# Three second-layer weight loads move from SyncE's queue to GpSimd's, and SyncE's other loads are reordered

## The chip, the cores and the metric

The kernel runs as one program on the eight cores of a Trainium2 chip, each on its own share of the queries, with no exchange between cores. The metric is the device time of the slowest core in microseconds. Each core has five engines with instruction streams of their own: TensorE (matrix products), VectorE, ScalarE, GpSimd (elementwise work) and SyncE, which here only issues transfers. An engine works through its stream in order; engines wait for each other, and for transfers, on semaphores. Transfers are issued into a queue by the engine that asks for them. In the rows, PE is TensorE's products, PEld its weight loads, DVE is VectorE, ACT ScalarE, POOL GpSimd, and SPq SyncE's issues.

## What is computed

One block over 2048 tokens of width 128, in float32: a layer norm, attention with 16 heads and a bias by relative position, and a mixture of 8 experts (top 2 by a softmax gate) whose output passes through silu and multiplies the attention's.

```python
xn = layernorm(x)
s = attention(xn, Wq, Wk, Wv, Wo, rel_bias_emb)      # 16 heads of 64, bias by bucketed distance
logits = xn @ Wr + br
gates = softmax over the two largest logits, 0 elsewhere
h = relu(einsum('td,edh->teh', xn, W1) + b1)          # 8 experts, 128 -> 512
y = einsum('teh,eho->teo', h, W2) + b2                # 512 -> 128
out = einsum('te,teo->to', gates, y)
return x + s * silu(out)
```

## The kernel before

Each core owns 256 queries (two tiles of 128) and computes with all 2048 keys. The program is one hand-written stream per engine. A first stretch, some 70 us long, prepares everything: it normalises the tokens, turns and multiplies weights (the keys' and queries' weights into a form that works on tokens directly, the values' with the output weights into `B`), makes the queries and the first keys, and runs nearly all of the experts. Then comes the attention loop, 8 pairs of heads by 8 steps over the keys: scores into `ST` (L605, L610), exponentials on ScalarE (L855), a split into a high and a low part (L862, L418), products with the tokens into `CT` (L631).

Most products are made of two parts in a reduced float32 (a high part rounded by ScalarE, a low part as the difference, by GpSimd or VectorE), so an expert's first layer `W1` is split after its load: `high_w` on ScalarE (L793), then `low_w` on GpSimd (L387) or VectorE (L980), which raises `w1_split`. The second layer `W2` is used as it is loaded. `W1` and `W2` have three places each (`WR = 3`): expert e uses place e % 3, so a fourth load of either waits until the first expert is through with its place.

The order of the first stretch is written out by hand, in one table per engine, as words like `down.0`, kind and number. The words that matter here:

- TensorE (`TENSOR_ORDER`, L83): `up.e` is an expert's first layer (L439 to L441, 12 products); `down.e` its second (`down`, L547; 16 products at L554 that accumulate into `YB`), which waits for `W2` of that expert; `a.i` turns weights of queries and keys, `x.c` a quarter of the tokens, `k.i` makes keys, `b.i` the product of values' and output weights, `m.i` the maxima for the first pair of heads. The order around the first second layer is `q.0 x.0 down.0 up.1 a.2 a.3 x.1 x.2 k.0 up.2 q.1 b.0 m.0 k.1 x.3 up.3 k.2 k.3 m.1 down.1`.
- ScalarE (`SCALAR_ORDER`, L87): `w.e` is `high_w`, and stands in line with what ScalarE does for the keys (`k.i`, L782) and the tokens (`x.c`, L786): `... q.1 b.0 b.1 w.4 k.1 xh.0 x.3 hidden.2 k.2 k.3 ...`.
- GpSimd (`POOL_ORDER`, L97): `w_low.e` is `low_w`; `norm.c` scales a quarter of the tokens (L381); `marks.0` is `lift` (L395 to L407), five small operations of which the later ones wait for the ones before; `v.0` is `free_values` (L370), which waits for the values' and the output weights.
- SyncE (`LOAD_ORDER`, L101): each word is a load. `w1.e` and `w2.e` are the experts' weights, 256 KB each; `q`, `k`, `v`, `o` the attention's weights, 512 KB each; `x.0`, `x.1` the tokens; `store` writes the bias by distance to memory, and `tables.p` (three transfers) reads it back for pair p in the form the loop adds. Some words wait before they issue: `store` for ScalarE's two pieces of the bias, `w1.3` and later for `w1_split` of three experts earlier, `o` for the queries' weights to be turned, `w2.3` and later for `down` of three experts earlier, `tables.0` for the store. Everything behind such a word waits with it.

A load of SyncE goes into its place when its word's turn comes:

```python
def load_second_layer(e):
    if e >= WR:
        sp.wait_ge(y_ready, share("down", e - WR) + 1)
    sp.dma_start(W2[:, e % WR, :, :], w2[:, e, :, :]).then_inc(w_in[e % WR], 16)
```

The functions that the change touches, and what calls them:

Of the kernel before, what the change touches and what calls it, by code (L numbers as in the profile page):

```python
# [56 lines left out]
WR = 3  # L57
# [10 lines left out]
def jobs(text):  # L68

    return [(job.split(".")[0], int(job.split(".")[1])) for job in text.split()]  # L70
# [26 lines left out]
POOL_ORDER = jobs(  # L97
    "w_low.0 norm.1 w_low.1 norm.2 marks.0 w_low.2 v.0 w_low.5 w_low.6 w_low.7 xh_low.2 xh_low.3")
SCALAR_LOADS = jobs(
    "ident.0 diffs.0 b1.0 emb.0")  # L100
LOAD_ORDER = jobs(  # L101
    "x_own.0 router.0 x.0 w1.0 router_bias.0 b2.0 x.1 q.0 far.0 w1.1 store.0 w1.2 k.0 w2.0 w1.3 o.0 v.0 tables.0 "
    "w2.1 tables.1 w2.2 w1.4 w2.3 w1.5 w2.4 w2.5 w2.6 w1.6 w2.7 w1.7 tables.2 row.0")

TENSOR_STEPS = [[jobs(slot) for slot in step.split("|")] for step in (
    "||max.0", "max.1|keys_first.1|keys_second.1 max.2", "||max.3", "max.4||max.5",
# [47 lines left out]
def raw(ap):  # L154

    return ap.bitcast(F32)


def build(nc, x, x_own_d, wqT, wkT, wvT, wo, emb, wr, br, w1, b1, w2, b2, diffs, far_rows, ident_c, out):
    vec = nc.dram_tensor("bias_by_distance", [H, VEC], F32, kind="Internal").ap()  # L160
    with ExitStack() as ctx:
        t_ = lambda name, shape, dt=F32: ctx.enter_context(nc.sbuf_tensor(name, shape, dt))
        s_ = lambda name: ctx.enter_context(nc.semaphore(name))
# [14 lines left out]
        xe, x_own, xq = t_("xe", [P, NT, D]), t_("x_own", [P, QT, D]), t_("xq", [P, QT, D])  # L178
# [13 lines left out]
        far = t_("far", [P, STEPS, H])  # L192
# [3 lines left out]
        W1, W2 = t_("W1", [P, WR, FF]), t_("W2", [P, WR, NJ, D])  # L196
# [18 lines left out]
        far_h, far_l, marks = t_("far_h", [P, STEPS, H], F32R), t_("far_l", [P, STEPS, H]), t_("marks", [P, 3])  # L215
# [15 lines left out]
        rest_in = [s_(f"rest_in{i}") for i in range(2)]  # L231
        q_in, k_in, vo_in, route_in, br_in, b1_in, b2_in = (s_(n) for n in ("q_in", "k_in", "vo_in", "route_in", "br_in", "b1_in", "b2_in"))
        w1_in, w_in = [s_(f"w1_in{i}") for i in range(WR)], [s_(f"w_in{i}") for i in range(WR)]
        vec_out, out_done = s_("vec_out"), s_("out_done")
        tab_in = [s_(f"tab_in{i}") for i in range(TR)]

# [31 lines left out]
        def wait_both(engine, pair, count):  # L268


            for r in range(2):
                engine.wait_ge(pair[r], count)
# [16 lines left out]
        with nc.Block() as block:  # L289
# [68 lines left out]
            @block.gpsimd  # L358
            def _(pool):

                nc.gpsimd.memset(raw(MR[:, :, :]), 1.0).then_inc(m_ready, 1)
                nc.gpsimd.memset(raw(QZ), 0.0).then_inc(m_ready, 1)
                nc.gpsimd.memset(raw(xh[:, :, 0:1]), 1.0).then_inc(ones_ready, 1)
                nc.gpsimd.memset(raw(xl[:, :, 0:1]), 0.0).then_inc(ones_ready, 1)
                nc.gpsimd.memset(B[:, :, :, D:D + 1], 0.0).then_inc(pchain, 1)
                pool.wait_ge(pchain, 1)
                nc.gpsimd.memset(B[0:1, :, :, D:D + 1], 1.0).then_inc(b_col, 1)


                def free_values():  # L370
                    pool.wait_ge(vo_in, 32)
                    nc.gpsimd.tensor_copy(v0[:, :], WV[:, :, 0]).then_inc(pchain, 1)
                    pool.wait_ge(pchain, 2)
                    nc.gpsimd.tensor_tensor(WV[:, :, :], WV[:, :, :], v0[:, :].unsqueeze(2).to_broadcast([P, NPAIR, D]),
                                            ALU.subtract).then_inc(wv_ready, 1)

                def normalise(c):

                    pool.wait_ge(scale_ready, c // 2 + 1)
                    for t in range(c * TC, (c + 1) * TC):  # L380
                        last = nc.gpsimd.tensor_scalar(xe[:, t, :], xe[:, t, :], mv[:, t, 0:1], rs[:, t:t + 1], ALU.subtract,  # L381
                                                       ALU.mult)
                    last.then_inc(xe_ready[c], 1)

                def low_w(e):
                    pool.wait_ge(w1_high, e + 1)
                    nc.gpsimd.tensor_tensor(W1l[:, e % 2, :], W1[:, e % WR, :], raw(W1h[:, e % 2, :]), ALU.subtract).then_inc(w1_split[e], 1)  # L387

                def low_tokens(c):

                    ts = slice(c * TC, (c + 1) * TC)
                    pool.wait_ge(xh_ready, c + 1)
                    nc.gpsimd.tensor_tensor(xl[:, ts, 1:], xe[:, ts, 1:], raw(xh[:, ts, 1:]), ALU.subtract).then_inc(xparts, 1)

                def lift():  # L395


                    pool.wait_ge(far_in, 16)
                    pool.wait_ge(ident_in, 16)
                    nc.gpsimd.tensor_copy(far_h[:, :, :], far[:, :, :]).then_inc(far_chain, 1)  # L400
                    nc.gpsimd.tensor_tensor(marks[:, :], ident[:, 0:3 * ONE:ONE], ident[:, DK:DK + 3 * ONE:ONE], ALU.add).then_inc(far_chain, 1)
                    pool.wait_ge(far_chain, 2)
                    nc.gpsimd.tensor_tensor(far_l[:, :, :], far[:, :, :], raw(far_h[:, :, :]), ALU.subtract).then_inc(far_chain, 1)
                    pool.wait_ge(far_chain, 3)
                    nc.gpsimd.tensor_scalar(far_l[:, :, :], far_l[:, :, :], marks[:, 2:3], marks[:, 1:2], ALU.mult, ALU.add).then_inc(far_chain, 1)
                    pool.wait_ge(far_chain, 4)
                    nc.gpsimd.tensor_scalar(far_h[:, :, :], raw(far_h[:, :, :]), marks[:, 0:1], None, ALU.mult).then_inc(far_chain, 1)  # L407
                setup = {"norm": normalise, "marks": lambda i: lift(), "v": lambda i: free_values(), "w_low": low_w, "xh_low": low_tokens}
                for kind, i in POOL_ORDER:
                    setup[kind](i)  # L410

                for n in range(NSTEP):
                    for h in range(2 if n < LAST_PAIR else 1):
                        if h == 0:
                            pool.wait_ge(hi_done, n + 1)
                            if n >= RS:
                                wait_both(pool, pv_done, n - RS + 1)
                        nc.gpsimd.tensor_tensor(PL[:, n % RS, :, h, :], PR[:, n % RP, :, h, :], raw(PH[:, n % RS, :, h, :]),  # L418
                                                ALU.subtract).then_inc(lo_done, 1)

                pool.wait_ge(acc_ready, 1)
                nc.gpsimd.tensor_tensor(acc[:, 0, :], acc[:, 0, :], y[:, 0, :], ALU.mult).then_inc(pchain, 1)
                pool.wait_ge(pchain, 3)
                nc.gpsimd.tensor_tensor(y[:, 0, :], acc[:, 0, :], x_own[:, 0, :], ALU.add).then_inc(res_ready[0], 1)

            @block.tensor
            def _(pe):
# [31 lines left out]
                def own_tokens():  # L459

                    pe.wait_ge(ident_in, 16)
                    pe.wait_ge(xq_ready, 1)
                    bank = small_bank(("xq", 0))
                    for t in range(QT):
                        last = nc.tensor.transpose(bank[:, t * P:(t + 1) * P], xq[:, t, :], ident[:, :])
                    last.then_inc(xqT_ready, 1)
# [73 lines left out]
                def share_place(*job):  # L540

                    if share(*job):
                        pe.wait_ge(y_read, share(*job))
                    else:
                        pe.wait_ge(lg_read, 1)

                def down(e):  # L547
                    share_place("down", e)
                    pe.wait_ge(w_in[e % WR], 16 * (e // WR + 1))
                    for t in range(QT):  # L550
                        for j in range(NJ):
                            if t == 0:
                                pe.wait_ge(h_ready, e * NJ + j + 1)
                            last = nc.tensor.matmul(YB[:, t * D:(t + 1) * D], hT[:, e % 2, j, t * P:(t + 1) * P],  # L554
                                                    W2[:, e % WR, j, :], start=j == 0, stop=j == NJ - 1)
                    last.then_inc(y_ready, 1)
# [17 lines left out]
                def second_bias():  # L574
# [4 lines left out]
                    for t in range(QT):  # L579
                        last = nc.tensor.matmul(YB[:, t * D:(t + 1) * D], gT[:, t * P:(t + 1) * P], b2_s[:, :], start=True, stop=True)  # L580
                    last.then_inc(y_ready, 1)

                setup = {"warm": constant_products, "u": bias_by_distance, "xq": lambda i: own_tokens(), "a": turn_weights, "k": first_keys, "b": values_by_output,
                         "route": lambda i: route(), "q": queries, "x": tokens, "up": up, "down": down, "m": first_maxima,
                         "gt": lambda i: turn_gates(), "bias2": lambda i: second_bias()}
                for kind, i in TENSOR_ORDER:
# [715 lines left out]
```

## Time and profile before

| | |
|---|---|
| median of 3 runs | 284.63 us (284.57 to 285.34) |
| the profiled execution's own time | 283.83 us |
| its span, slowest core (core 3) | 282.0 us |
| spans of the eight cores | 273.6 to 282.0 us |
| TensorE busy on core 3 | 254.0 us, 90% |
| VectorE, ScalarE, GpSimd busy | 192.9, 188.4, 176.1 us |
| moved by transfers | 12.99 MB, 12.31 of them issued by SyncE |

The profile is of one execution. A core's span is from its first to its last instruction; times in rows are us from its start unless they say ns. A row of the timeline has the start, the duration, the engine, the line, the operation, what it writes and reads, how many instructions are merged, and in brackets how long the engine had been idle just before and what ended that. A busy share counts matrix and elementwise work, not waits and not the issue of transfers. TensorE's granted clock is given as a share of full speed.

### The profile page before, as it was taken

Reading aid. Unit: us, or ns where it says so; the run is one execution under the profiler, and the core shown is the slowest. Engines: PE = TensorE matmul, PEld = TensorE weight load, DVE = VectorE, ACT = ScalarE, POOL = GpSimd, SP = SyncE. Lnnn points to the kernel's source line nnn. Section 1 sums busy time; section 2 is a strip of 40 time slices with the busy share of each in tenths; the row PEclk is TensorE's granted clock in tenths of the full one; section 3 lists DMA queues with packets and bytes.
Section 4 is the critical chain, followed back from the end, with each engine's and each line's share of the span. In section 5 each row is a group of like instructions: output and inputs, shape, how many; then the busy total and the mean of one; then the engine's idle time right before and its main releaser. Section 6 shows DMA issues by size and latency. Waiting matters only on the chain.

```text
span 282.0 us, 6250 instructions; the slowest of 8 cores (273.6 to 282.0 us)
## 1 busy us (share of the span) xinstructions
PE 254.0 (90%) x2422; PEld 214.7 (76%) x2422; DVE 192.9 (68%) x371; ACT 188.4 (67%) x234; POOL 176.1 (62%) x155
## 2 busy tenths in 40 slices
PE   1977928999889999999999999999999999999992
PEld 0177727998667887987898799889878987977871
DVE  3489816799589188747946892896579288814884
ACT  2278624648386786878677767767786776879740
POOL 2059400115268977786797779778867877795441
PEclk9999986999999999999999999999999999999997
DMA  5767940252003000300200030003000000000000
GB/s 132 210 209 189 169 147 20 75 140 74 0 3 82 3 1 2 84 0 3 79 6 0 2 85 0 2 17 68 2 0 3 0 2 2 2 3 0 2 0 19
DMA packets 17548, 12.99 MB, mean 46 GB/s; under 512 B 10040, under 2 KB 14912, under 8 KB 17520
## 3 DMA queue, kind: packets, MB, share of 16 engines
q1 hardware_dynamic: 14688, 12.31, 17.3%
q10 hardware_dynamic: 2832, 0.29, 0.9%
q8 instruction: 19, 0.31, 0.4%
q14 instruction: 9, 0.07, 0.1%
HBM read 12.38 MB, written 0.20 MB: 45 GB/s over the span
## 4 chain that ended last, share of the span: by engine, by line
PE 67%; DVE 13%; DMA 8%; SPq 4%; issue 3%; ACT 3%; DVEq 0%; ACTq 0%
PE CT L631 24%; PE ST L605 14%; PE DB L677 7%; PE DB L660 5%; DMA W<-in_w 5%; PE ST L610 4%; PE CT L554 4%; DMA PR<-in_wqT 3%; PE DB L695 3%; DVE mx L1098 3%; DVE W1S L1142 2%; DVE PL L1184 2%; ACT PR L855 1%; DVE K L1142 1%; SPq L346 1%
## 5 line engine op out<-in xcount | busy, mean ns | idle before, releaser
L418 POOL TENSOR_TENSOR PL<-PR,PH 128x512 fp32r<-128x512 f32 x120 | 153.3, 1301 | 50.2 <-ACT PH L862 50.0
L855 ACT ACTIVATE PR<-ST 128x1024 f32<-128x1024 f32 x64 | 65.8, 1028 | 42.9 <-DVE ST L1127 28.2
L1098 DVE TENSOR_REDUCE mx<-DB 128x4 f32<-128x1024 f32 x56 | 67.8, 1222 | 8.4 <-PE DB L660 7.2
L862 ACT ACTIVATE PH<-PR 128x1024 fp32r<-128x1024 f32 x64 | 67.8, 1060 | 6.0
L631 PE MATMUL CT<-PH,xh 64*128 64x512 f32 x256 | 53.4, 396 | 1.0 <-DVE PL L1184 0.6
L631 PE MATMUL CT<-PH,xl 64*128 64x512 f32 x256 | 52.5, 389 | 0.0
L631 PE MATMUL CT<-PL,xh 64*128 64x512 f32 x256 | 52.4, 388 | 0.0
L605 PE MATMUL ST<-Qh,K 64*128 64x256 f32 x384 | 41.0, 286 | 2.2 <-DVE K L1005 1.1
L605 PEld LDWEIGHTS ST<-Qh,K 64*128 64x128 f32 x384 | 32.9, 184 | 9.1 <-ACT PR L855 6.1
L387 POOL TENSOR_TENSOR W1S<-W,W1S 128x512 fp32r<-128x512 f32 x6 | 7.8, 1293 | 45.2 <-ACT W1S L793 45.2
L1127 DVE TENSOR_TENSOR ST<-ST,edge 128x180 f32<-128x180 f32 x16 | 5.6, 350 | 40.2 <-PE ST L610 40.2
L631 PEld LDWEIGHTS CT<-PH,xh 64*128 64x128 f32 x256 | 26.3, 184 | 3.9 <-POOL PL L418 1.0
L631 PEld LDWEIGHTS CT<-PH,xl 64*128 64x128 f32 x256 | 26.3, 184 | 3.2
L631 PEld LDWEIGHTS CT<-PL,xh 64*128 64x128 f32 x256 | 26.4, 185 | 3.1
L610 PE MATMUL ST<-MR,LIFT 64*128 64x512 f32 x128 | 26.1, 391 | 0.0
L605 PE MATMUL ST<-Ql,K 64*128 64x256 f32 x192 | 19.7, 277 | 0.0
L660 PE MATMUL DB<-K,Qh 64*128 64x512 f32 x80 | 16.8, 410 | 2.2 <-DVE W1S L1142 1.4
L554 PEld LDWEIGHTS CT<-W,hT 128*128 128x128 f32 x128 | 16.1, 200 | 1.3 <-issue 0.7
L554 PE MATMUL CT<-W,hT 128*128 128x128 f32 x128 | 16.6, 285 | 0.1
L605 PEld LDWEIGHTS ST<-Ql,K 64*128 64x128 f32 x192 | 15.2, 185 | 0.0
L605 PE MATMUL ST<-Qh,W1S 64*128 64x256 f32 x128 | 13.6, 280 | 0.0
L610 PEld LDWEIGHTS ST<-MR,LIFT 64*128 64x128 f32 x128 | 12.9, 185 | 0.1
(196 smaller groups left out, 422.8 us busy)
## 6 DMA issues: line engine op xcount, KB each, us to landing
W<-in_w SPq DMA_DIRECT2D x16, 256.0 KB, 5.7
tab<-bias_by_distance SPq DMA_DIRECT2D x8, 384.0 KB, 3.2
edge<-bias_by_distance SPq DMA_DIRECT2D x16, 90.0 KB, 3.5
xe<-in_x SPq DMA_DIRECT2D x2, 512.0 KB, 9.4
PR<-in_wqT SPq DMA_DIRECT2D x1, 512.0 KB, 9.0
PR<-in_wkT SPq DMA_DIRECT2D x1, 512.0 KB, 5.5
PR<-in_wo SPq DMA_DIRECT2D x1, 512.0 KB, 4.9
PR<-in_wvT SPq DMA_DIRECT2D x1, 512.0 KB, 6.4
```

What stands on the lines that cost most here:

```text
L418: nc.gpsimd.tensor_tensor(PL[:, n % RS, :, h, :], PR[:, n % RP, :, h, :], raw(PH[:, n % RS, :, h, :]), ALU.subtract).then_inc(lo_done, 1)
L554: last = nc.tensor.matmul(YB[:, t * D:(t + 1) * D], hT[:, e % 2, j, t * P:(t + 1) * P], W2[:, e % WR, j, :], start=j == 0, stop=j == NJ - 1)
L605: nc.tensor.matmul(ST[:, r * CH + i * NQ:r * CH + (i + 1) * NQ], keys[lane(r), tile], qs[lane(r), g, :], start=k == i == 0, stop=False, sk ...
L610: nc.tensor.matmul(ST[:, r * CH:(r + 1) * CH], LIFT[lane(r), s, g:g + 1].to_broadcast([DK, P]), MR[lane(r), g % 2, :].unsqueeze(1).to_broa ...
L631: last = nc.tensor.matmul(CT[:, r * CH:(r + 1) * CH], tokens_[lane(r), t, :], ps_[lane(r), :], start=t == k == 0, stop=t == NT - 1 and k == 2)
L660: nc.tensor.matmul(place[:, r * CH:(r + 1) * CH], Qh[lane(r), g + 1, t * P:(t + 1) * P], keys[lane(r), c % 2 * CH:(c % 2 + 1) * CH], start ...
L677: last = nc.tensor.matmul(place[:, c * CH:(c + 1) * CH], wk[lane(r), pair, :], xs[lane(r), cs], start=k == 0 and not second, stop=k == 2 a ...
L695: last = nc.tensor.matmul(place[:, t * CH + h * (D + 1):t * CH + (h + 1) * (D + 1)], ctx_s[lane(r), q0:q0 + P], B[lane(r), g - 1, h, :], s ...
L855: nc.scalar.activation(PR[:, n % RP, :, :, :].rearrange("p i h q -> p h i q"), ST[:, :].rearrange("p (h i q) -> p h i q", i=2, h=2), ACT.E ...
L862: nc.scalar.activation(PH[:, n % RS, :, :, :], PR[:, n % RP, :, :, :], ACT.Copy).then_inc(hi_done, 1)
L1098: nc.vector.reduce_max(mx[:, :, t, 2 * c:2 * c + 2], place_of("max", j, g)[:, :].rearrange("p (h s k) -> p h s k", h=2, s=2), AX).then_inc ...
L1142: nc.vector.tensor_tensor(lo, place_of("keys_first", half, g)[:, :], raw(hi), ALU.subtract).then_inc(kl_saved, 2)
```

## The change

In `LOAD_ORDER`, `w2.0`, `w2.1` and `w2.2` are gone. The store of the bias goes behind `w1.2` and `k.0`, `v.0` ahead of `o.0`, `w1.4` up from behind `w2.2` to right behind `o.0`, `w1.5` behind `tables.0`, and `tables.1` behind `w2.3`. In `POOL_ORDER`, `w2.0` stands behind `marks.0`, `w2.1` and `w2.2` behind `v.0`; a new function on GpSimd issues them, each with a semaphore of its own (`w_early`), and `down` waits for that for the first three experts. The count on `w_in` for the later ones is one load lower. Nothing is computed in another way, and the orders of TensorE, ScalarE and VectorE are untouched.

```diff
--- before.py
+++ after.py
@@ -95,12 +95,12 @@
     "sum.4 m_max.10 q_low.2 m_max.11 sum.5 m_max.12 m_max.13 q_low.3 m_max.14 m_max.15 combine.0 xh_low.1 k_low.4 "
     "k_low.5 sum.6")
 POOL_ORDER = jobs(
-    "w_low.0 norm.1 w_low.1 norm.2 marks.0 w_low.2 v.0 w_low.5 w_low.6 w_low.7 xh_low.2 xh_low.3")
+    "w_low.0 norm.1 w_low.1 norm.2 marks.0 w2.0 w_low.2 v.0 w2.1 w2.2 w_low.5 w_low.6 w_low.7 xh_low.2 xh_low.3")
 SCALAR_LOADS = jobs(
     "ident.0 diffs.0 b1.0 emb.0")
 LOAD_ORDER = jobs(
-    "x_own.0 router.0 x.0 w1.0 router_bias.0 b2.0 x.1 q.0 far.0 w1.1 store.0 w1.2 k.0 w2.0 w1.3 o.0 v.0 tables.0 "
-    "w2.1 tables.1 w2.2 w1.4 w2.3 w1.5 w2.4 w2.5 w2.6 w1.6 w2.7 w1.7 tables.2 row.0")
+    "x_own.0 router.0 x.0 w1.0 router_bias.0 b2.0 x.1 q.0 far.0 w1.1 w1.2 k.0 store.0 w1.3 v.0 o.0 w1.4 "
+    "tables.0 w1.5 w2.3 tables.1 w2.4 w2.5 w2.6 w1.6 w2.7 w1.7 tables.2 row.0")
 
 TENSOR_STEPS = [[jobs(slot) for slot in step.split("|")] for step in (
     "||max.0", "max.1|keys_first.1|keys_second.1 max.2", "||max.3", "max.4||max.5",
@@ -231,6 +231,7 @@
         rest_in = [s_(f"rest_in{i}") for i in range(2)]
         q_in, k_in, vo_in, route_in, br_in, b1_in, b2_in = (s_(n) for n in ("q_in", "k_in", "vo_in", "route_in", "br_in", "b1_in", "b2_in"))
         w1_in, w_in = [s_(f"w1_in{i}") for i in range(WR)], [s_(f"w_in{i}") for i in range(WR)]
+        w_early = [s_(f"w_early{i}") for i in range(WR)]
         vec_out, out_done = s_("vec_out"), s_("out_done")
         tab_in = [s_(f"tab_in{i}") for i in range(TR)]
 
@@ -405,7 +406,13 @@
                     nc.gpsimd.tensor_scalar(far_l[:, :, :], far_l[:, :, :], marks[:, 2:3], marks[:, 1:2], ALU.mult, ALU.add).then_inc(far_chain, 1)
                     pool.wait_ge(far_chain, 4)
                     nc.gpsimd.tensor_scalar(far_h[:, :, :], raw(far_h[:, :, :]), marks[:, 0:1], None, ALU.mult).then_inc(far_chain, 1)
-                setup = {"norm": normalise, "marks": lambda i: lift(), "v": lambda i: free_values(), "w_low": low_w, "xh_low": low_tokens}
+                def load_second_layer(e):
+
+
+                    nc.gpsimd.dma_start(W2[:, e, :, :], w2[:, e, :, :]).then_inc(w_early[e], 16)
+
+                setup = {"norm": normalise, "marks": lambda i: lift(), "v": lambda i: free_values(), "w_low": low_w, "xh_low": low_tokens,
+                         "w2": load_second_layer}
                 for kind, i in POOL_ORDER:
                     setup[kind](i)
 
@@ -546,7 +553,10 @@
 
                 def down(e):
                     share_place("down", e)
-                    pe.wait_ge(w_in[e % WR], 16 * (e // WR + 1))
+                    if e < WR:
+                        pe.wait_ge(w_early[e], 16)
+                    else:
+                        pe.wait_ge(w_in[e % WR], 16 * (e // WR))
                     for t in range(QT):
                         for j in range(NJ):
                             if t == 0:
```

On SyncE, from the load of the second expert's first layer on, before (W1 and W2 are the experts' layers, PR the place of the attention's weights, tab and edge a pair's tables):

```order
L296 DMA W1<-in_w1 128x512
L322 DMA bias_by_distance<-tab 16x1024
L296 DMA W1<-in_w1 128x512
L346 DMA PR<-in_wkT 128x1024
L302 DMA W2<-in_w2 128x512
L296 DMA W1<-in_w1 128x512
L328 DMA PR<-in_wo 128x1024
L346 DMA PR<-in_wvT 128x1024
L308 DMA tab<-bias_by_distance 128x2x384
L311 DMA edge<-bias_by_distance 128x2x90 x2
L302 DMA W2<-in_w2 128x512
```

and behind these rows the second table, w2.2 and only then w1.4. After, from the same load on:

```order
L297 DMA W1<-in_w1 128x512 x2
L347 DMA PR<-in_wkT 128x1024
L323 DMA bias_by_distance<-tab 16x1024
L297 DMA W1<-in_w1 128x512
L347 DMA PR<-in_wvT 128x1024
L329 DMA PR<-in_wo 128x1024
L297 DMA W1<-in_w1 128x512
L309 DMA tab<-bias_by_distance 128x2x384
L312 DMA edge<-bias_by_distance 128x2x90 x2
L297 DMA W1<-in_w1 128x512
L303 DMA W2<-in_w2 128x512
```

The fifth expert's first layer is the seventh row here, and the first load of W2 that is left is w2.3, in the last row.

On GpSimd, from the second round of token scaling (L381) to the splits of later experts, before:

```order
L381 TENSOR_SCALAR xe<-xe,mv,rs 128x128 x4
L400 CAST far_h<-far 128x128
L401 TENSOR_TENSOR marks<-ident 128x3
L403 TENSOR_TENSOR far_l<-far,far_h 128x128
L405 TENSOR_SCALAR far_l<-far_l,marks 128x128
L407 TENSOR_SCALAR far_h<-far_h,marks 128x128
L387 TENSOR_TENSOR W1S<-W1,W1S 128x512
L372 COPY v0<-PR 128x8
L374 TENSOR_TENSOR PR<-PR,v0 128x1024
L387 TENSOR_TENSOR W1S<-W1,W1S 128x512 x3
```

After:

```order
L382 TENSOR_SCALAR xe<-xe,mv,rs 128x128 x4
L401 CAST far_h<-far 128x128
L402 TENSOR_TENSOR marks<-ident 128x3
L404 TENSOR_TENSOR far_l<-far,far_h 128x128
L406 TENSOR_SCALAR far_l<-far_l,marks 128x128
L408 TENSOR_SCALAR far_h<-far_h,marks 128x128
L412 DMA W2<-in_w2 128x512
L388 TENSOR_TENSOR W1S<-W1,W1S 128x512
L373 COPY v0<-PR 128x8
L375 TENSOR_TENSOR PR<-PR,v0 128x1024
L412 DMA W2<-in_w2 128x512 x2
L388 TENSOR_TENSOR W1S<-W1,W1S 128x512 x3
```

The rows of L412 are new: one load of W2 behind the last operation of `marks.0`, two behind `v.0`.

## Rows read from the trace of the kernel before

**Rows 1.** Spans of three of the cores, and their mean granted TensorE clock.
```profile
core 3: 282.0 us, clock 0.982
...
core 6: 273.6 us, clock 0.998
core 7: 280.9 us, clock 0.993
```

**Rows 2.** Waits of core 3: us in total, times, longest us.
```profile
ACT W1S L793 <- DMA W<-in_w: 11.1, 2, 6.2
DVE K L1005 <- ACT K L782: 7.2, 3, 6.0
...
PE DB L439 <- DVE xTl L1010: 6.0, 1, 6.0
```

**Rows 3.** The chain that ended last, core 3: start us, us, what.
```profile
26.67 13.65 DMA W<-in_w
```

**Rows 4.** TensorE's timeline on core 3: `down.0`, `up.2`, keys, `down.1`, the attention loop.
```profile
21.75 2.02 PE L554 MATMUL CT<-W,hT 128*128 128x128 f32 x16
...
29.49 0.39 PE L439 MATMUL ST<-xqTh,W1S 128*128 128x256 f32 x1
...
43.29 0.77 PE L439 MATMUL DB<-xTh,WKTh 128*128 128x512 f32 x1 [6.03 <-DVE xTl L1010]
...
45.13 2.65 PE L554 MATMUL CT<-W,hT 128*128 128x128 f32 x16
...
71.76 0.51 PE L605 MATMUL ST<-Qh,K 64*128 64x256 f32 x4 [1.13 <-DVE K L1005]
```

**Rows 5.** The same timeline on core 7: `down.0`, `down.1`, the attention loop.
```profile
27.61 3.62 PE L554 MATMUL CT<-W,hT 128*128 128x128 f32 x16 [4.39 <-issue]
...
44.61 1.95 PE L554 MATMUL CT<-W,hT 128*128 128x128 f32 x16
...
70.53 0.51 PE L605 MATMUL ST<-Qh,K 64*128 64x256 f32 x4 [1.12 <-DVE K L1005]
```

**Rows 6.** The same timeline on core 6: `down.0`, `down.1`.
```profile
20.96 2.02 PE L554 MATMUL CT<-W,hT 128*128 128x128 f32 x16 [1.97 <-issue]
...
37.43 1.95 PE L554 MATMUL CT<-W,hT 128*128 128x128 f32 x16
```

**Rows 7.** GpSimd's timeline on core 3: split of w1.1, end of `marks.0`, values' weights.
```profile
21.54 1.34 POOL L387 TENSOR_TENSOR W1S<-W,W1S 128x512 fp32r<-128x512 f32 x1 [2.51 <-ACT W1S L793]
...
27.57 0.61 POOL L407 TENSOR_SCALAR far_h<-far_h,marks 128x128 fp32r<-128x128 f32 x1
...
29.65 1.90 POOL L374 TENSOR_TENSOR PR<-PR,v 128x1024 f32<-128x1024 f32 x1
```

**Rows 8.** The last operation of `marks.0` in GpSimd's timelines of core 6 and core 7.
```profile
25.12 0.61 POOL L407 TENSOR_SCALAR far_h<-far_h,marks 128x128 fp32r<-128x128 f32 x1
...
29.28 0.61 POOL L407 TENSOR_SCALAR far_h<-far_h,marks 128x128 fp32r<-128x128 f32 x1
```

**Rows 9.** SyncE's issues on core 3, start and us: w2.0, and later w1.5.
```profile
16.00 0.43 SPq L302 DMA_DIRECT2D W<-in_w  x1
...
29.74 2.06 SPq L296 DMA_DIRECT2D W<-in_w  x1
```

**Rows 10.** Issue to landing: L302 (w2) and ScalarE's loads, core 3; last row core 7.
```profile
DMA to landing us min/median/max: 2.8/4.5/14.0
...
tab<-in_diffs ACTq DMA_DIRECT2D x1, 128.0 KB, 4.1
...
emb_s<-in_emb ACTq DMA_DIRECT2D x1, 2.0 KB, 6.3
...
emb_s<-in_emb ACTq DMA_DIRECT2D x1, 2.0 KB, 10.1
```

**Rows 11.** Stretches of core 7: us, engines' busy us, then PEclk, DMA share, GB/s.
```profile
24.00:27.60 3.60, 0.00 (x0) 0.02 (x1) 3.60 (x17) 3.11 (x6) 3.60 (x5) 0.99 1.00 265
27.60:31.20 3.60, 3.59 (x18) 3.60 (x19) 1.05 (x7) 0.00 (x0) 3.25 (x7) 0.53 1.07 257
31.20:36.00 4.80, 4.10 (x32) 3.63 (x31) 2.10 (x5) 2.69 (x5) 2.09 (x2) 1.00 0.97 230
```

## The prediction

> **What bounds the kernel now.** I read the spans of the cores first. They run from 273.6 us (core 6) to 282.0 (core 3), and the slowest core sets the time [rows 1]. All cores do the same work, so the 8.4 us between them must be waiting, and the waits of core 3 show it: ScalarE waits 11.1 us in two pieces for first-layer weights (6.2 the longer), and behind that VectorE waits for keys and TensorE 6.0 us for the low part of the tokens [rows 2]. The chain in order of time gives the cause: the fifth expert's first layer (w1.4), issued by SyncE at 26.67, needs 13.65 us to land, at 40.32 [rows 3], because everything issued ahead of it is still being moved. ScalarE's split of w1.4 stands ahead of the keys and tokens that TensorE wants next; TensorE stands until 43.29 [rows 4] and then starts cold.
>
> Then I read two places of TensorE on several cores: `down.0` (the first second-layer product, 16 matmuls) and `down.1`. On core 3 they start at 21.75 and 45.13, the attention loop at 71.76 [rows 4]. On core 7 it is 27.61, 44.61 and 70.53 [rows 5]; on core 6 20.96 and 37.43 [rows 6]. From the attention loop to the end it is 282.0 - 71.76 = 210.2 on core 3 and 280.9 - 70.53 = 210.4 on core 7: a constant. So what differs is decided ahead of the loop, and a core's end is its start of `down.0` plus a fixed rest, as long as nothing is waited for in between. That rest is 280.9 - 27.61 = **253.3** on core 7 and 273.6 - 20.96 = **252.6** on core 6. On core 3 it is 282.0 - 21.75 = 260.25, and the 7 us more are the wait for w1.4 and the cold clock after it.
>
> **What the change takes away.** In SyncE's queue w1.4 goes right behind the values' and output weights, ahead of both tables; w2.0, w2.1 and w2.2 leave that queue. So three loads of 256 KB and two tables of 0.57 MB each by their shapes no longer stand ahead of it: 1.9 MB, at the 257 to 265 GB/s of core 7's busy stretch [rows 11] some 7 us of transfer. Its issue moves from 26.67 to about 23 (it waits for the split of w1.1, which ends at 22.88 on core 3 [rows 7]). It then lands near 30, and ScalarE, which asked for it at 34.1 (40.3 less 6.2), finds it there. Every core then has the rest of cores 6 and 7; for core 3 that is worth 7 us, for the slowest core at most 1.1, since core 7's 280.9 comes next.
>
> **What it adds: w2.0 comes too late.** `down.0` needs w2.0. Before, SyncE issues it at 16.00 on core 3 [rows 9], and `down.0` starts at 21.75 without a wait. Now GpSimd issues it, as the step behind `marks.0`. GpSimd reaches that place only after two rounds of token scaling and two weight splits: the last operation of `marks.0` (L407) ends at 28.18 on core 3 [rows 7], at 25.73 on core 6 and 29.89 on core 7, the first and the last of the eight [rows 8]. Nothing in the change makes GpSimd earlier there: its chain hangs on x, the queries' weights and w1.1, which are issued in the same order ahead of everything that moved. So w2.0 is issued 12 us later than now on core 3, and 6 us after `down.0` wants it. TensorE works in order, and behind `down.0` stand `up.1`, the keys' weights, the tokens and all else; while it stands there ScalarE and VectorE run dry too.
>
> When does w2.0 land? No transfer issued by GpSimd is in this trace, so I bound it. Shortest: the quickest second-layer load landed 2.8 us after SyncE's issue [rows 10]. Longest: the nearest row to a second queue beside a full one is ScalarE's at the start, where 128 KB took 4.1 us and 2 KB 6.3, on core 7 10.1 [rows 10]. At 28 to 33 us SyncE's queue still holds w1.4 and the first table, some 0.8 MB, so w2.0 shares the engines with them but no longer stands behind 2 MB. I take **4.5 us**, near the 128 KB row, since that size is closest to 256 KB; it can't be a gain, as GpSimd can't issue ahead of its own waits in `marks.0`. The page "DMA: Bandwidth & Descriptors" of the Trainium skill (Anatomy of one DMA) fits a transfer from GpSimd as 2.0 us plus its bytes over 436 GB/s, an estimate of 2.6 us here, close to SyncE's 2.8; no run here shows GpSimd's own yet. By that page the forecast below would be 287.5 in place of 289.4.
>
> `down.0` then starts at 28.18 + 4.5 = 32.7 on core 3 and at 29.89 + 4.5 = 34.4 on core 7. TensorE has stood for some 11 us by then and is cold. Core 7 shows such a start now: it stood 4.39 us ahead of `down.0`, then the granted clock is 0.53 from 27.6 to 31.2, that is mostly 1.2 GHz, and 1.00 (2.4 GHz) after [rows 11]; `down.0` took 3.62 us there [rows 5] against 2.02 on core 6 [rows 6]. The rest of 253.3 holds that start, so I use it.
>
> **The sum.** Core 3: 32.7 + 253.3 = 286.0, 4.0 more than the 282.0 of now. Core 7: 34.4 + 253.3 = 287.7, 5.7 more. Which core starts late may differ from one execution to another (core 7's start here was held by that late small load), so I take the middle, +4.8. The profiled execution took 283.83 us, 1.8 over its span; the median of the plain runs is 284.63. On that median: 284.63 + 4.8 = **289.4 us**.
>
> **Edits that cost nothing here, and their cover.** An issue takes SyncE 0.43 us, up to 2.06 on a full queue [rows 9]; I give GpSimd the same. Its issue of w2.0 delays its split of w1.2 and its work on the values' weights, 1.34 and 1.90 us [rows 7]: done 5.5 us after `marks.0` at the worst. `up.2` wants the split 7.7 us after the start of `down.0` [rows 4], that is 12 us after `marks.0`, and the values stand behind `up.2`: 6 us of cover. w2.1 and w2.2 are issued behind that, near 33 to 35, and `down.1` wants w2.1 17 us after `down.0` [rows 5], near 50. The bias store now stands behind w1.2 and the keys' weights, the first table behind w1.4; its first reader is behind `up.2`. GpSimd wants both values' and output weights, so their exchange is nothing. The second table now waits behind w2.3, which waits for `down.0`: issued near 37, and wanted in the attention loop, after 71. w1.5 waits for the split of w1.2 as before and is issued near 31 against 29.74 [rows 9]; its reader comes after `down.2`.
>
> **The rivals.** (a) *w2.0 lands in time after all.* If GpSimd's queue issues the load ahead of the work before it, `down.0` isn't held, w1.4's wait is gone, and the slowest core is core 7 as now: 280.9 for 282.0, so about 283.5 us. It decides at 282.0 - 253.3 = 28.7: `down.0` would have to start by then on every core. Against it: L407 ends at 28.18 and 29.89, a landing costs 2.8 at least, and L407 itself, ahead of the issue, starts at 27.57 on core 3 behind a wait. (b) *The second queue is starved.* w2.0 lands as ScalarE's 2 KB did on core 7, 8 to 10 us after its issue in place of 4.5: +8.3 to +10.3, 293 to 295. For it: SyncE's loads are many; against it: its queue runs empty near 33, because w1.5 waits for GpSimd and w2.3 for `down.0` itself. (c) *The wait for w1.4 stays as well*, so the new order doesn't do what it says. Then core 3 keeps its 260.25 behind `down.0`: 32.7 + 260.25 = 293.0, 11 more, 295.6. Against it: 7 us less lies ahead of w1.4 in the queue, and ScalarE asks 11 us later.
>
> **How the numbers follow.** Forecast 0.80, (a) 0.07, (b) 0.10, (c) 0.03. Within the forecast the ends are core 3 with 2.8 us and the rest of 252.6 (28.18 + 2.8 + 252.6 = 283.6: +1.6, 286.2) and core 7 with 6.3 us (29.89 + 6.3 + 253.3 = 289.5: +7.5, 292.1). To hold 8 in 10 with the near end of (b): 286.3 to 293.2. About 0.3% (0.9 us) is what a measurement of this kernel can tell from no change. Slower takes the forecast, nearly all of it, (b) and (c): 0.92; (a) splits into faster 0.04 and same 0.04.
>
> **What would show it.** Right: TensorE waits some 8 to 11 us ahead of `down.0` on core 3, for the load of W2; GpSimd's issue lies right behind the end of `marks.0`; ScalarE's wait for first-layer weights shrinks and the 6.0 us of TensorE before the keys are gone; the rest behind `down.0` is within 1 us of 253.3 on every core; the clock is low once, right after the wait. Wrong: `down.0` before 28 us; a wait inside the rest (for the split of w1.2, for the values' weights, or for w1.4), which would put its own length on top; or a GpSimd that comes to `marks.0` earlier or later than now.

## The result, and the profile after

The changed kernel takes 289.28 us (median of 4 runs, 288.06 to 289.9) against 284.99 for the kernel before in the same comparison: a ratio of 1.0132, 95% interval 1.0073 to 1.0191. The interval leaves out 1, so the loss is clear of the noise. The forecast was 289.4, in a range of 286.3 to 293.2. In some executions the cores of one die show a lower granted clock (0.82 to 0.86 in one execution of a run below, of 300.67 us) and the time is some per cent longer; the ratios here and below leave those out, so they need not be the quotient of the medians.

The spans of the cores after, of which [rows 1] showed three before:

```profile
core 2: 287.7 us, clock 0.971
core 3: 283.5 us, clock 0.981
core 4: 282.5 us, clock 0.981
...
core 6: 284.8 us, clock 0.976
core 7: 287.5 us, clock 0.979
```

The fastest core is now at 282.5 us, about where the slowest was. The slowest is core 2. Its waits after (us in total, times, longest us):

```profile
ACT WKTh L768 <- PE DB L484: 12.5, 1, 12.5
DVE WKTl L985 <- ACT WKTh L768: 11.9, 1, 11.9
...
PE CT L564 <- issue: 10.1, 1, 10.1
```

The wait at L564 is `down.0` (L554 before), and the two above it are ScalarE and VectorE, which want the keys' weights that TensorE would turn behind `down.0`: all three engines stand for one load. The word "issue" means that the profile pairs the wait with no instruction. What it is shows when GpSimd and TensorE are read side by side. GpSimd's timeline on core 3 after (start, us, engine, line, operation):

```profile
25.34 0.61 POOL L408 TENSOR_SCALAR far_h<-far_h,marks 128x128 fp32r<-128x128 f32 x1
25.91 0.78 POOL L412 DMA_DIRECT2D W<-in_w  x1
26.72 1.27 POOL L388 TENSOR_TENSOR W1S<-W,W1S 128x512 fp32r<-128x512 f32 x1
```

TensorE's timeline on core 3 after, which answers to [rows 4], with `down.0`, `down.1` and the start of the attention loop:

```profile
30.26 3.62 PE L564 MATMUL CT<-W,hT 128*128 128x128 f32 x16 [11.05 <-issue]
47.24 1.95 PE L564 MATMUL CT<-W,hT 128*128 128x128 f32 x16
...
73.17 0.50 PE L615 MATMUL ST<-Qh,K 64*128 64x256 f32 x4 [1.12 <-DVE K L1015]
```

GpSimd issues w2.0 right behind the last operation of `marks.0`, at 25.91, and `down.0` starts at 30.26 after standing for 11.05 us. The wait for w1.4 is gone: ScalarE's wait on core 3, 11.1 us in [rows 2], is now

```profile
ACT W1S L803 <- DMA W<-in_w: 1.2, 2, 0.9
```

and the 6.03 us of TensorE at 43.29 in [rows 4] have no counterpart. From `down.0` to the end it is 283.5 - 30.26 = 253.2 us on core 3, where it was 260.25. The stretches of core 2 show the rest (us from the start, then busy us of TensorE, its weight loads, VectorE, ScalarE, GpSimd, then granted clock, DMA share, GB/s):

```profile
24.00:28.00 4.00, 0.00 (x0) 0.00 (x0) 4.00 (x19) 3.37 (x7) 4.00 (x7) 0.63 0.84 261
28.00:32.00 4.00, 0.00 (x0) 0.00 (x0) 0.67 (x5) 0.00 (x0) 3.69 (x7) 0.50 0.31 73
32.00:34.00 2.00, 0.41 (x2) 0.44 (x3) 0.00 (x0) 0.00 (x0) 1.92 (x2) 0.50 0.64 197
34.00:38.00 4.00, 4.00 (x21) 4.00 (x21) 0.00 (x0) 0.00 (x0) 1.11 (x3) 0.50 0.60 149
```

TensorE does nothing from 24 to 32, ScalarE runs dry by 28 and VectorE within a microsecond of it, and while they wait the transfers fall to 73 GB/s: SyncE's queue is stuck too, because its next loads wait for GpSimd and for `down.0`. The granted clock is 0.50 (1.2 GHz) from 28 on, and still is in the first 4 us of work, up to 38.

### The profile page after: what moved, and what is told of

Read it like the earlier page. It is cut to its first block, busy times and chain, and to the rows that moved or that the text cites. A ratio compares the mean times of both kernels' runs of the same rounds, so it can differ in the third digit from the quotient of the medians.

```text
span 287.7 us, 6250 instructions; the slowest of 8 cores (282.5 to 287.7 us)
## 1 busy us (share of the span) xinstructions
PE 254.9 (89%) x2422; PEld 215.7 (75%) x2422; DVE 191.3 (66%) x371; ACT 188.5 (66%) x234; POOL 178.2 (62%) x158
## 3 DMA queue, kind: packets, MB, share of 16 engines
q1 hardware_dynamic: 14256, 11.53, 15.2%
## 4 chain that ended last, share of the span: by engine, by line
PE 69%; DVE 13%; issue 7%; DMA 4%; ACT 4%; SPq 2%; ACTq 0%; DVEq 0%
PE CT L641 22%; PE ST L615 13%; PE DB L687 6%; PE CT L564 5%; PE DB L670 5%; PE ST L620 4%; DMA PR<-in_wqT 4%; PE DB L705 3%; DVE mx L1108 3%; ACT PR L865 2%; DVE W1S L1152 2%; DVE PL L1194 2%; DVE K L1152 1%; SPq L347 1%; PE DB L446 1%
## 5 line engine op out<-in xcount | busy, mean ns | idle before, releaser
L564 PE MATMUL CT<-W,hT 128*128 128x128 f32 x128 | 17.6, 296 | 10.1 <-issue 10.1
L564 PEld LDWEIGHTS CT<-W,hT 128*128 128x128 f32 x128 | 16.9, 209 | 11.1 <-issue 10.7
```

## The experiments

My theory: the loss is w2.0's late issue, which holds TensorE at `down.0`; SyncE's new order is a gain. Rivals: a load issued by GpSimd is dear in itself; SyncE's new order is what costs; the two waits add up.

**w2.0 alone given back to SyncE.**

```diff
-    "... norm.2 marks.0 w2.0 w_low.2 v.0 w2.1 w2.2 ..."          # GpSimd
+    "... norm.2 marks.0 w_low.2 v.0 w2.1 w2.2 ..."
-    "... w1.1 w1.2 k.0 store.0 w1.3 v.0 o.0 w1.4 "               # SyncE
+    "... w1.1 w1.2 k.0 w2.0 store.0 w1.3 v.0 o.0 w1.4 "
```

> The changed kernel with w2.0 alone given back to SyncE, behind the keys' weights; w2.1 and w2.2 stay on GpSimd, the rest of the new order stays. Theory (the loss is the late issue of w2.0, and the rest of the new order is a gain): down.0 starts between 20 and 25 us without a wait of 9 to 11 us, nothing is waited for behind it, so the slowest core ends at its start of down.0 plus about 252.6 to 253.4: spans of 273 to 279, 279 to 283 us, that is faster than the kernel before (285.0). Rival queue (a load issued by GpSimd is dear in itself): two of three such loads remain, so 286 to 288. Rival order (SyncE's new order is what costs): stays near 289.

Measured: 279.59 us, ratio to the kernel before 0.9793 (0.9726 to 0.986). `down.0` starts between 20.01 and 22.69 on the eight cores, and waits 0.9 us at the most. One load's place turns a loss of 1.3% into a gain of 2.1%.

**The same queue, but early.** GpSimd issues w2.0 ahead of everything else in its table.

```diff
-    "w_low.0 norm.1 w_low.1 norm.2 marks.0 w2.0 w_low.2 v.0 w2.1 w2.2 ..."
+    "w2.0 w_low.0 norm.1 w_low.1 norm.2 marks.0 w_low.2 v.0 w2.1 w2.2 ..."
```

> The changed kernel with GpSimd's issue of w2.0 as the first word of its table, ahead of the split of w1.0, and nothing else. Theory: the same queue, but early: w2.0 lands long before 20 us, down.0 isn't held, 279 to 283 us as in the run with w2.0 on SyncE. Rival queue: all three loads remain on GpSimd, so near 289. Rival order: near 289.

Measured: 279.88 us, ratio 0.9829 (0.9779 to 0.988). All three loads are GpSimd's, and TensorE no longer waits at `down.0` on any core. Core 3, GpSimd's issue and then TensorE's `down.0`:

```profile
1.97 0.72 POOL L412 DMA_DIRECT2D W<-in_w  x1
```

```profile
24.62 1.95 PE L564 MATMUL CT<-W,hT 128*128 128x128 f32 x16
```

So neither GpSimd's queue nor SyncE's order is the cause: the first two rivals fall.

**Only w2.0 moved.** The kernel before, with w2.0 taken from SyncE and put behind `marks.0`, the rest as it was.

```diff
-    "... w1.2 k.0 w2.0 w1.3 o.0 v.0 tables.0 w2.1 tables.1 w2.2 w1.4 ..."
+    "... w1.2 k.0 w1.3 o.0 v.0 tables.0 w2.1 tables.1 w2.2 w1.4 ..."
-    "... norm.2 marks.0 w_low.2 v.0 w_low.5 ..."
+    "... norm.2 marks.0 w2.0 w_low.2 v.0 w_low.5 ..."
```

> The kernel before with one thing of the change: w2.0 issued by GpSimd behind marks.0. SyncE keeps its old order without w2.0, w2.1 and w2.2 stay on SyncE, w1.4 stays behind both tables. Theory: down.0 starts 3 to 5 us behind the end of marks.0, ScalarE asks for w1.4 some 11 us later than before and finds it landed, so the loss is all of the change's: 288 to 290. Rival order: near 285, since the old order is back. Rival sum (the two waits add, the new order of w1.4 was needed to hide one): 293 to 296.

Measured: 294.03 us, ratio 1.033 (1.0278 to 1.0381). My theory missed: it is 4.7 us worse than the change itself. The number is that of the rival sum, but its mechanism isn't there: ScalarE's longest wait for first-layer weights is 2.8 us on any core, and the rest behind `down.0` is 252.8 to 254.0 us on all eight, as without a wait for w1.4. Core 4, GpSimd and then TensorE:

```profile
26.69 0.78 POOL L412 DMA_DIRECT2D W<-in_w  x1
```

```profile
38.14 3.75 PE L564 MATMUL CT<-W,hT 128*128 128x128 f32 x16 [17.63 <-issue]
```

The issue lies where it lies in the change, but the load takes 11.4 us to land. On the eight cores it is 7.6 to 11.8 us, where the change has medians of 3.2 to 4.4 for its three. The stretches of that core (columns as above):

```profile
28.00:32.00 4.00, 0.00 (x0) 0.00 (x0) 0.00 (x0) 0.00 (x0) 2.80 (x3) 0.50 0.97 175
32.00:36.00 4.00, 0.00 (x0) 0.00 (x0) 0.00 (x0) 0.00 (x0) 0.00 (x0) 0.50 0.92 117
36.00:38.00 2.00, 0.00 (x0) 0.00 (x0) 0.00 (x0) 0.00 (x0) 0.00 (x0) 0.50 0.81 288
```

The DMA engines are 81 to 97% busy there, with SyncE's tables and weights; in the change they are 31% busy from 28 to 32. So I formed a second theory, that SyncE's backlog sets the landing.

**Less traffic around w2.0.** The same kernel with both tables behind w2.3, which waits for `down.0`.

```diff
-    "... w1.3 o.0 v.0 tables.0 w2.1 tables.1 w2.2 w1.4 w2.3 w1.5 ..."
+    "... w1.3 o.0 v.0 w2.1 w2.2 w1.4 w2.3 tables.0 tables.1 w1.5 ..."
```

> The kernel with only w2.0 on GpSimd (294.0), with both tables moved behind w2.3 in SyncE's queue, so that 1.1 MB of SyncE's traffic no longer lies around w2.0. Theory, formed after that run (w2.0 lands late there, 8 to 11 us after its issue, because its queue shares the engines with SyncE's backlog): landing falls to 4 to 6 us, time 288 to 291. Rival (the landing has another cause than the traffic): stays at 293 to 295.

Measured: 289.55 us, ratio 1.0221 (1.0175 to 1.0268). w2.0 lands 3.4 to 5.2 us after its issue; on core 7

```profile
W<-in_w POOLq DMA_DIRECT2D x1, 256.0 KB, 4.8
```

Nothing but two tables of SyncE's was put back (what stood behind them is issued that much earlier), and w2.0, in another queue, lands some 5 us sooner. So what SyncE moves beside it does decide the landing here. How busy the engines are doesn't tell it, though. On core 0 w2.0 is issued at 27.44 and lands in 4.2 us, and these are the stretches there (columns as above):

```profile
26.00:28.00 2.00, 0.00 (x0) 0.00 (x0) 0.24 (x1) 0.00 (x0) 1.80 (x4) 0.50 0.94 306
28.00:30.00 2.00, 0.00 (x0) 0.00 (x0) 0.00 (x0) 0.00 (x0) 1.89 (x4) 0.50 0.92 294
```

The engines are about as busy as on core 4 of the run before, but move 294 to 306 GB/s where they moved 117 to 175 there. By their shapes the tables come in rows of 360 and 1536 bytes and the experts' weights in rows of 2 KB; whether it was the tables' amount or their kind that held w2.0 up is not shown.

**One step later.** The changed kernel with w2.0 behind GpSimd's split of w1.2.

```diff
-    "... norm.2 marks.0 w2.0 w_low.2 v.0 w2.1 w2.2 ..."
+    "... norm.2 marks.0 w_low.2 w2.0 v.0 w2.1 w2.2 ..."
```

> The changed kernel with GpSimd's issue of w2.0 one step later, behind its split of w1.2 (1.27 us). Theory: down.0 starts 1.27 us later on every core and the end moves by as much: 290.6 against 289.3. Rival (the transfers in front of w2.0 set its landing, not the issue): no change, 289.3.

Measured: 290.33 us, ratio 1.0205 (1.0144 to 1.0266), whose interval overlaps the change's own, so the times alone don't settle it. The traces do: from the end of `marks.0` to the start of `down.0` it is 4.8 to 6.1 us on the eight cores (median 4.9), in the change 3.2 to 4.3 (median 3.4). `down.0` follows the issue.

**`down.0` later in TensorE's order.** The changed kernel with all its loads, and one word of TensorE's moved.

```diff
-    "... q.0 x.0 down.0 up.1 a.2 a.3 x.1 x.2 k.0 up.2 q.1 b.0 m.0 k.1 ..."
+    "... q.0 x.0 up.1 a.2 a.3 x.1 x.2 k.0 up.2 q.1 b.0 m.0 down.0 k.1 ..."
```

> The changed kernel, all loads as in it, with down.0 some 12 us later in TensorE's order, behind m.0. Theory (the loss is that an in-order engine stands at down.0 while its other work is ready): w2.0 lands at 30 to 34, down.0 now comes up at 33 to 38, so TensorE hardly waits and runs up.1 to m.0 in the meantime: 279 to 282. Rival queue (GpSimd's loads are dear in themselves, or hold GpSimd up): near 289.

Measured: 281.7 us, ratio 0.9931 (0.9891 to 0.9972). w2.0 is as late as in the change (issued at 28.52 on core 7), but `down.0` now starts at

```profile
34.91 1.95 PE L564 MATMUL CT<-W,hT 128*128 128x128 f32 x16
```

without a wait. So what costs is the place of the consumer in an in-order stream, against the landing of its data. Not all of the loss comes back: this run is some 2 us slower than the two above with an early w2.0.

**The gain by itself.** First SyncE's new order with every load on SyncE:

```diff
-    "... w_low.1 norm.2 marks.0 w2.0 w_low.2 v.0 w2.1 w2.2 w_low.5 ..."
+    "... w_low.1 norm.2 marks.0 w_low.2 v.0 w_low.5 ..."
-    "... w1.2 k.0 store.0 w1.3 v.0 o.0 w1.4 tables.0 w1.5 w2.3 ..."
+    "... w1.2 k.0 w2.0 store.0 w1.3 v.0 o.0 w1.4 tables.0 w2.1 w2.2 w1.5 w2.3 ..."
```

> The changed kernel without GpSimd's issues: w2.0 on SyncE behind the keys' weights, w2.1 and w2.2 on SyncE behind the first table, the rest of the new order as it is. Theory (the gain is SyncE's order, GpSimd's queue adds nothing of its own): 279 to 281, as with w2.0 alone given back (279.6). Rival (what leaves SyncE's queue is worth something by itself): 282 to 285.

Measured: 278.84 us, ratio 0.984 (0.9781 to 0.9899), not to be told from the run with two loads on GpSimd (0.9793, 0.9726 to 0.986). GpSimd's queue adds nothing that these runs can tell. Then the kernel before with a single word moved:

```diff
-    "... w1.3 o.0 v.0 tables.0 w2.1 tables.1 w2.2 w1.4 w2.3 ..."
+    "... w1.3 o.0 v.0 w1.4 tables.0 w2.1 tables.1 w2.2 w2.3 ..."
```

> The kernel before with one word of SyncE's order moved: w1.4 right behind the values' weights, ahead of both tables, w2.1 and w2.2; all loads on SyncE. Theory: ScalarE's wait for w1.4 is gone, and the slowest core ends at its start of down.0 (21 to 27.6) plus 252.6 to 253.3: 279 to 283. Rival (what stood in front of w1.4 now is waited for in its place, at down.1 or the first maxima): 283 to 286.

Measured: 281.37 us, ratio 0.9901 (0.9839 to 0.9964). The wait for w1.4 is gone, but `down.0` waits for w2.0 on six of the eight cores, 0.9 to 4.9 us, longest on core 4:

```profile
24.59 3.75 PE L554 MATMUL CT<-W,hT 128*128 128x128 f32 x16 [4.91 <-issue]
```

There w2.0 still stands behind the store of the bias in SyncE's queue, which waits for ScalarE: it is issued at 15.8 to 18.1 on the eight cores. In the run before this one it stands ahead of the store and is issued at 8.6 to 12.8, and TensorE waits for it on two cores, 1.7 us at most. The best versions, all near 279 us, have both: w1.4 ahead of the tables, and w2.0 early.

## Why the prediction was right, and where a term was off

**What bounds the kernel:** right. The constant tail held: from the attention loop to the end it is 283.5 - 73.17 = 210.3 on core 3 after. The rest behind `down.0` was forecast as 253.3 within 1 us on every core; it is 253.2 to 254.6, so core 6 (284.8 - 30.23 = 254.6), the largest, is 0.3 outside. Most of what core 6 has more than core 3 is the cold start: from `down.0` to the third quarter of the tokens it takes 7.05 us on core 3 and 7.98 on core 6. The granted clock is 1.00 from 34 to 36 on core 3 and 0.59 on core 6. The rows (TensorE, core 3 and then core 6, beside the 30.26 above):

```profile
37.31 0.63 PE L530 MATMUL DB<-ident,xe 128*128 128x128 f32 x4 [0.70 <-DVE WKTl L985]
```

```profile
30.23 3.75 PE L564 MATMUL CT<-W,hT 128*128 128x128 f32 x16 [9.88 <-issue]
...
38.21 0.63 PE L530 MATMUL DB<-ident,xe 128*128 128x128 f32 x4 [0.70 <-DVE WKTl L985]
```

On core 7 the rest is 287.5 - 33.21 = 254.3 for another reason: w1.7 came late and held the split that `up.7` wants:

```profile
72.38 0.39 PE L446 MATMUL DB<-xqTh,W1S 128*128 128x256 f32 x1 [1.48 <-POOL W1S L388]
```

**What the change takes away:** right, and shown alone by the run with one word moved. The estimate "at most 1.1 us for the slowest core" was too small. I took core 7's late start as a limit that the change leaves alone, but it was itself a wait of 4.39 us [rows 5] for w2.0, which stood behind the store of the bias in the old order. SyncE issued it at 15.6 to 19.8 on the eight cores, and at 8.6 to 13.3 with w2.0 given back ahead of the store. Before, six of the eight cores wait there, 1.65 to 4.39 us, so it wasn't a chance of one core. With w2.0 ahead of the store, or first in GpSimd's table, the slowest core of the profiled executions is at 276.9 to 277.5 us, 4.5 to 5.1 below 282.0.

**w2.0 comes too late:** right, and shown by three runs: back on SyncE, early on GpSimd, and with the consumer later. The landing was mis-sized: 4.5 us from the end of `marks.0` to `down.0`, measured 3.2 to 4.3. The fit on the page "DMA: Bandwidth & Descriptors" of the Trainium skill (Anatomy of one DMA), an estimate of 2.6 us, lay below all eight. The reason that I gave for the size, that w2.0 shares the engines with 0.8 MB of SyncE's traffic, isn't what happened. SyncE issued w1.4 at 20.61 on core 3, not at 23, and that traffic was through, or nearly, when w2.0 was issued. Core 2 moved 73 GB/s over the 4 us from 28 to 32, some 0.3 MB in all, and core 6, where w2.0 was issued at 26.74 and `down.0` started at 30.23, this:

```profile
26.00:28.00 2.00, 0.00 (x0) 0.00 (x0) 0.00 (x0) 0.00 (x0) 1.87 (x4) 0.50 0.05 12
```

So the 4.5 us came near for another reason than the one I gave. Where the old order's traffic does lie beside w2.0, in the run with it alone moved, the landing is 7.6 to 11.8 us: that is rival (b)'s mechanism, which the change itself avoids by emptying SyncE's queue.

**The sum:** core 7 was forecast at 287.7 and came to 287.5, from a start of `down.0` at 33.21 (forecast 34.4) and a rest 1 us longer: two errors that cancel, so that the agreement to 0.2 us is partly luck. Core 3 was forecast at 286.0 and came to 283.5, because `marks.0` ended at 25.95 there and not at 28.18. Which core starts late differs by the execution, as assumed; taking the middle was a choice, and that it gives the median to 0.1 us is luck too: the change cost 4.3 us on 284.99, where 4.8 on 284.63 was forecast.

**Edits at no cost:** right, except for w1.7 on core 7, which I didn't name; it cost 1.48 us there. **Rivals:** (a) didn't happen: `down.0` starts at 29.31 at the earliest (core 4), and its price of 283.5 was too high, since the run with an early issue came to 279.88: it kept core 7's late start, which was a wait for the same load. (c) didn't happen.

## What to carry to other kernels

Before a load moves to another engine's queue, find the time at which that engine reaches the new place, and hold it against the time at which the consumer asks for the data; which queue it is matters far less than that. A second queue isn't by itself a way around the first one's backlog: what helped the late load here was to issue two tables behind it and not ahead. And where a consumer waits in an in-order stream, look for work behind it that is ready: moving the consumer may give back most of what the late load costs (here 7.6 us of 9.4, against the run with the early issue on GpSimd).

## What the runs showed of the hardware that I had not expected

A load issued by GpSimd shows as a transfer kind of its own. In the page after, by queue (packets, MB, share of 16 engines):

```profile
q1 hardware_dynamic: 14256, 11.53, 15.2%
q0 software_dynamic: 240, 0.79, 1.1%
```

The three loads are 240 packets there; SyncE's queue lost 14,688 - 14,256 = 432 for the same bytes. An issue takes GpSimd 0.78 us when alone (0.72 as its first word), and two in a row take 1.10 together in the change, up to 1.34 in other runs. The size of the landing's dependence on other queues was new to me as well: the same 256 KB, issued behind the same `marks.0`, land within 3.3 us on core 4 of the change and in 11.8 on core 5 with only w2.0 moved.
